# Turning the gate stage's rounded x by DMA transposes, and preparing down's weights beside the product maximum

## The chip, the cores and the metric

The kernel runs on one core of a Trainium2 chip. TensorE (PE) multiplies, and loads its weights beside that (PEld); VectorE (DVE), ScalarE (ACT) and GpSimd (POOL) work element by element; SyncE (SP) issues the DMAs. The metric is the device time of one execution in microseconds (us). Three runs of the kernel before gave a median of 4322.23 us (4318.01 to 4326.76).

## The reference

One decoder layer on x of 16 batches of 512 tokens with 512 features, each sublayer added to its input and normalised over the features:

```
x = layernorm(x + infini_attention(x))      # 16 heads of 32, segments of 64 tokens
x = layernorm(x + cross_attention(x, ctx))  # 77 context rows
x = layernorm(x + ffn(x))
```

The infini-attention walks over the segments of a batch and carries a memory M and a sum z:

```
sq, sk = elu(q) + 1, elu(k) + 1
A_mem  = sq @ M / (sq . z)
A_dot  = softmax(causal(q @ k.T / sqrt(dk))) @ v
A      = beta * A_mem + (1 - beta) * A_dot
M     += sk.T @ (v - sk @ M / (sk . z));  z += sum(sk)
```

The feed-forward part is quantised. act_qdq rounds a whole tensor to 16 bits by its own largest magnitude, so nothing that follows it can start before that maximum is known:

```
x    = act_qdq(x)
up   = act_qdq(x @ dequant(w_up).T)
gate = act_qdq(x @ dequant(w_gate).T)
gate = act_qdq(gate * round_u16(sigmoid(gate)))
o    = act_qdq(gate * up)
out  = o @ dequant(w_down).T       # weights: 4 bits, a scale for each 32 inputs
```

## The kernel before, in words

The program is written engine by engine: in each stage every engine has its own instruction list, and semaphores order them. The order of work on an engine is the order of the code; there is no planner. All DMAs go through SP's queue, in the order of its list. A stage is a block: the next one begins when all engines have finished it.

Precision: a float32 product is made of three products of rounded halves (hi*hi, hi*lo, lo*hi), each with 512 columns moving, accumulated in PSUM.

**Self-attention** (`self_phase`). A tile is 128 tokens, that is two segments; 64 tiles n. In a tile PE does, in this order: `turn_sk` (key features of the tile turned, by matmuls with the identity, 8 of them with 64 columns of weights), `scores` (a causal mask is added by 4 matmuls, then 32 small ones), `read_memory` for the first segment (4 matmuls with 128 columns of weights: in each, the segment's own 64 columns of one kind of feature beside 64 of the other), `turn_top`, `turn_o` (the tile before), a third of a projection of the next block (`item`, 12 matmuls), `write_memory`, `flipped_scores` (the scores again with keys on partitions, a transposed causal mask added first by 4 matmuls), `project_o`, `read_memory` for the second segment, `item`, `attend`, `write_memory`, `item`. ACT exponentiates the flipped scores into `p_t`, which `attend` reads. POOL adds the memory's part to the attention (L531) and raises variances to -1/2.

**Gate stage** (`gate_stage`). 16 blocks of 512 tokens, x rounded to 16 bits. A block: ACT rounds x into `x_int` (L1389), DVE makes it float32 again (L1425), PE turns it by 16 transposes into PSUM (L1365), ACT moves each quarter to `xt_int` (L1395), ACT and DVE split that into hi (L1399) and lo (L1429). Then 12 groups j of 12 matmuls; ACT evacuates each (L1414), DVE takes two maxima of it (L1440, L1441), and SP stores after each four groups (L1350). The turning of block b+1 stands between the groups of block b: on PE and ACT behind j = 4 to 7, hi behind j = 8, lo behind j = 9. PE may be 6 groups ahead of the evacuation. x of the next block is loaded (L1345) when ACT has rounded the present one, which on SP stands behind the last store of the block before.

**Up stage** (`up_stage`) is the same product with x already turned: the gate stage keeps `xt_int` in HBM (L1347) for it.

**Product maximum** (`product_top_stage`). 48 groups of 128x2048: SP loads up (float32) and the rounded silu (16 bits), ACT takes magnitudes of both (L1654, L1656), DVE multiplies and keeps the maximum (L1665). A ring of 6 groups is loaded ahead; at the end, the first two blocks are loaded once more into the buffers of the down stage (L1645, L1646).

**Down's weights** (`ffn_weights_stage`, for w_down): 12 pieces of 128x512: DVE finds scales, rounds, scales back; PE turns; ACT makes hi (L1276), DVE lo (L1210).

**Down stage** (`down_stage`). 64 tiles of 128 tokens, 36 matmuls each. A block's up and silu are loaded together, with one semaphore, four tiles before it begins (L1698, L1700); ACT rounds a block of up in one instruction (L1727) between two of the tiles.

Of the kernel before, what the change touches and what calls it, by code (L numbers as in the profile page):

```python
# [20 lines left out]
P = 128  # L21
D = 512
# [66 lines left out]
def self_phase(nc, ident, identb, x, x_t, x1, w, beta, NB):  # L89
# [9 lines left out]
    with ExitStack() as ctx:  # L99
# [13 lines left out]
        def fetch_x(sp, c):  # L113
# [7 lines left out]
        feat = sb("feat", [P, 2, K, 4 * S])  # L121
# [8 lines left out]
        tri, tri_t = sb("tri", [P, P], BF16), sb("tri_t", [P, P], BF16)  # L130
        causal, causal_t = sb("causal", [P, S], BF16), sb("causal_t", [P, S], BF16)
# [14 lines left out]
                   scored topped top_turned top_moved flipped exped mixed a_recd a_done a_added  # L146
# [9 lines left out]
        CONSTS_POOL, CONSTS_DVE = 8, 14  # L156
# [74 lines left out]
        def _(pe):  # L231
# [30 lines left out]
            def read_memory(n, g, c, t):  # L262
# [46 lines left out]
            def flipped_scores(n, u, t):  # L309
# [21 lines left out]
            def attend(n, c, u, t):  # L331

                pe.wait_ge(s["exped"], n * 2 + 2)
# [40 lines left out]
            def emit(b, u, first, last, more):  # L374
                for t in range(4):
# [127 lines left out]
        def _(pool):  # L503
            nc.gpsimd.memset(tri[:, :], 0.0).then_inc(s["pool_consts"], 1)
            nc.gpsimd.memset(tri_t[:, :], 0.0).then_inc(s["pool_consts"], 1)
            pool.wait_ge(s["pool_consts"], 2)
# [1578 lines left out]
```

## Time and profile before

| | |
|---|---|
| median of three runs | 4322.23 us |
| the profiled execution | 4314.66 us |
| its span | 4312.9 us |
| PE busy | 3772.2 us (87%) |
| PEld busy | 3056.5 us (71%) |
| DVE busy | 2602.3 us (60%) |
| ACT busy | 1655.8 us (38%) |
| POOL busy | 529.2 us (12%) |
| granted clock, mean | 0.944 |

The stages by their time in the span: self-attention to about 1478 us, cross-attention to 2273, weights of gate and up to 2350, gate to 2960, up to 3508, product maximum 3520 to 3710, down's weights to 3760, down to the end.

A row of a timeline gives start and duration in us, the engine, the line of the code, the tile written and those read, the shape, how many instructions were merged, and in brackets the idle time before it and what ended that. PE's matmuls are pipelined: the duration of one is longer than the distance to the next, so the cost of a group of them is read from its start to the start of the next group. In a float32 matmul outside of the hi/lo scheme each instruction of the program shows as two in the trace. A row of busy times gives a stretch, its length, and for each engine the busy time and the number of instructions; then the granted clock (1.00 is 2.4 GHz, 0.50 is 1.2 GHz), the busy share of the 16 DMA engines and GB/s. A row of waits gives who waited for whom, us in total, how often, and the longest.

### The profile page before, as it was taken

How to read it: one execution, taken by the hardware profiler on the slowest of the kernel's cores; microseconds unless marked ns; L12 is line 12 of the kernel's file. 1: busy time of each engine (PE TensorE's matmuls, PEld its weight loads, DVE VectorE, ACT ScalarE, POOL GpSimd, SP SyncE). 2: the span in 40 equal slices, each digit the busy share in tenths (PEclk: the TensorE clock that was granted, in tenths of full speed). 3: DMA queues.
4: the chain of work that ended last, by engine and by line, in shares of the span. 5: the costliest groups of instructions: out<-in, count | busy, mean ns of one | idle time of the engine just before them, and what ended most of it. 6: DMA issues, size and time to landing. Idle time of an engine off the chain costs nothing. (4 is left out here: it accounts for less than half of the span.)

```text
span 4312.9 us, 90868 instructions
## 1 busy us (share of the span) xinstructions
PE 3772.2 (87%) x38672; PEld 3056.5 (71%) x38672; DVE 2602.3 (60%) x4614; ACT 1655.8 (38%) x2002; POOL 529.2 (12%) x472
## 2 busy tenths in 40 slices
PE   6999999999999599999994999997999940199999
PEld 5777777777788477777772777776888840087887
DVE  3565565656565557767767444444666646666766
ACT  3332323332332233333332333333666669533332
POOL 0111111111111111111110000000111100011121
PEclk9999999999999799999995999998999975599999
DMA  2111111111110212222212333333767769645553
GB/s 74 37 34 39 42 37 37 36 45 33 37 37 27 88 49 82 69 67 78 70 60 88 121 119 132 128 126 151 261 252 259 260 262 417 263 190 193 195 205 139
DMA packets 158704, 521.64 MB, mean 121 GB/s; under 512 B 30608, under 2 KB 30608, under 8 KB 129680
## 3 DMA queue, kind: packets, MB, share of 16 engines
q1 hardware_dynamic: 158352, 516.50, 33.2%
q8 instruction: 276, 4.52, 0.4%
q14 instruction: 76, 0.62, 0.0%
HBM read 331.89 MB, written 184.55 MB: 120 GB/s over the span
## 5 line engine op out<-in xcount | busy, mean ns | idle before, releaser
L1535 PE MATMUL up_acc<-up_xt_hi,ffn_wu_hi 128*128 128x512 f32 x768 | 299.7, 390 | 24.5 <-DVE up_xt_lo L1588 24.5
L1744 PE MATMUL dn_acc<-ffn_wd_hi,dn_o_hi 128*128 128x512 f32 x768 | 301.5, 393 | 19.1 <-DVE dn_o_lo L1769 19.1
L1440 DVE TENSOR_REDUCE ffn_gate_max<-ga_stage 128x1 f32<-128x512 f32 x192 | 131.2, 683 | 306.6 <-ACT ga_stage L1414 306.6
L531 POOL TENSOR_TENSOR a_att<-a_att,a_m_out 64x512 f32<-64x512 f32 x128 | 163.8, 1280 | 1222.1 <-DVE a_att L638 1213.2
L1378 PE MATMUL ga_acc<-ga_xt_hi,ffn_wg_hi 128*128 128x512 f32 x768 | 308.8, 402 | 5.0 <-DVE ga_xt_lo L1429 5.0
L1378 PE MATMUL ga_acc<-ga_xt_hi,ffn_wg_lo 128*128 128x512 f32 x768 | 303.5, 395 | 0.0
L1378 PE MATMUL ga_acc<-ga_xt_lo,ffn_wg_hi 128*128 128x512 f32 x768 | 303.3, 395 | 0.0
L1744 PE MATMUL dn_acc<-ffn_wd_lo,dn_o_hi 128*128 128x512 f32 x768 | 300.6, 391 | 0.0
L1744 PE MATMUL dn_acc<-ffn_wd_hi,dn_o_lo 128*128 128x512 f32 x768 | 300.2, 391 | 0.0
L1535 PE MATMUL up_acc<-up_xt_lo,ffn_wu_hi 128*128 128x512 f32 x768 | 299.3, 390 | 0.0
L1535 PE MATMUL up_acc<-up_xt_hi,ffn_wu_lo 128*128 128x512 f32 x768 | 299.2, 390 | 0.0
L1414 ACT ACTIVATE ga_stage<-ga_acc,ffn_xs 128x512 f32<-128x512 f32 x192 | 127.4, 687 | 262.2 <-PE ga_acc L1378 262.2
L1268 PE MATMUL wd_w_psum<-ident,wd_w_deq 128*128 128x128 f32 x48 | 13.4, 435 | 241.4 <-DVE wd_w_deq L1241 241.4
L1567 ACT ACTIVATE up_stage<-up_acc,ffn_xs 128x512 f32<-128x512 f32 x192 | 132.6, 690 | 188.0 <-PE up_acc L1535 174.7
L1596 DVE TENSOR_REDUCE ffn_up_top<-up_stage 128x1 f32<-128x512 f32 x192 | 126.6, 681 | 127.9 <-ACT up_stage L1567 127.9
L1733 ACT ACTIVATE dn_o_hi<-dn_p_int 128x1536 fp32r<-128x1536 int16 x64 | 95.2, 1487 | 263.8 <-PE dn_acc L1744 208.6
L451 ACT ACTIVATE a_p_t<-a_score 64x1024 f32<-64x1024 f32 x128 | 130.8, 1022 | 155.6 <-PE a_score L327 154.1
L1535 PEld LDWEIGHTS up_acc<-up_xt_hi,ffn_wu_hi 128*128 128x128 f32 x768 | 144.5, 188 | 54.9 <-DVE up_xt_lo L1588 25.0
L1268 PEld LDWEIGHTS wd_w_psum<-ident,wd_w_deq 128*128 128x128 f32 x48 | 8.6, 217 | 246.2 <-DVE wd_w_deq L1241 246.2
L1744 PEld LDWEIGHTS dn_acc<-ffn_wd_hi,dn_o_hi 128*128 128x128 f32 x768 | 145.2, 189 | 51.9 <-DVE dn_o_lo L1769 21.6
L630 DVE TENSOR_TENSOR a_state<-a_mem,a_state 32x132 f32<-32x132 f32 x512 | 148.8, 291 | 54.0 <-PE a_mem L285 48.9
L1378 PEld LDWEIGHTS ga_acc<-ga_xt_hi,ffn_wg_hi 128*128 128x128 f32 x768 | 146.8, 191 | 34.2 <-DVE ga_xt_lo L1429 5.2
(289 smaller groups left out, 9682.1 us busy)
## 6 DMA issues: line engine op xcount, KB each, us to landing
gate<-ga_stage SPq DMA_DIRECT2D x48, 1024.0 KB, 3.9
up_g_in<-gate SPq DMA_DIRECT2D x48, 1024.0 KB, 6.9
up<-up_stage SPq DMA_DIRECT2D x48, 1024.0 KB, 4.8
pt_u_in<-up SPq DMA_DIRECT2D x48, 1024.0 KB, 18.7
ffn_u_in<-up SPq DMA_DIRECT2D x16, 3072.0 KB, 10.1
silu<-up_h_int SPq DMA_DIRECT2D x48, 512.0 KB, 2.6
pt_h_in<-silu SPq DMA_DIRECT2D x48, 512.0 KB, 19.6
ffn_h_in<-silu SPq DMA_DIRECT2D x16, 1536.0 KB, 13.8
```

The costliest lines, as they stand in the source:

```text
L451: nc.scalar.activation(p_t[rows, g, :, :], score[rows, :, K * S:2 * K * S], ACT.Exp, scale=SCALE).then_inc(s["exped"], 1)
L531: nc.gpsimd.tensor_tensor(att[rows, r, :], att[rows, r, :], m_out[rows, g, :, :].rearrange("p h w -> p (h w)"), ALU.add).then_inc(s["a_add ...
L630: ins = nc.vector.tensor_tensor(old, mem[rows, 0, 0:K * MW].rearrange("p (f w) -> p f w", f=K), old, ALU.add)
L1268: last = nc.tensor.transpose(w_psum[:, n % 2, k * P:(k + 1) * P], w_deq[:, n % 2, k * P:(k + 1) * P], ident[:, :])
L1378: mm = nc.tensor.matmul(acc[:, n % 6, :], w[:, k, j * P:(j + 1) * P], x[:, k, :], start=(k == 0 and m == 0), stop=(k == K - 1 and m == 2))
L1414: nc.scalar.activation(stage[:, j // 4, j % 4, :], acc[:, n % 6, :], ACT.Copy, scale=xs[:, 1:2]).then_inc(evacuated, 1)
L1440: nc.vector.tensor_reduce(gate_max[:, n:n + 1], stage[:, j // 4, j % 4, :], AX, ALU.max)
L1535: mm = nc.tensor.matmul(acc[:, n % 8, :], w[:, k, j * P:(j + 1) * P], x[:, k, :], start=(k == 0 and m == 0), stop=(k == K - 1 and m == 2))
L1567: nc.scalar.activation(stage[:, i % 4, j, :], acc[:, n % 8, :], ACT.Copy, scale=xs[:, 1:2]).then_inc(evacuated, 1)
L1596: nc.vector.tensor_reduce(up_top[:, n:n + 1], stage[:, i % 4, j, :], AX, ALU.max, apply_absolute_value=True).then_inc(topped, 1)
L1733: nc.scalar.activation(o_hi[:, n % 2, :, :], p_int[:, n % 2, :, :], ACT.Copy).then_inc(s["hi_done"], 1)
L1744: mm = nc.tensor.matmul(acc[:, n % 4, :], o[:, n % 2, j, :], w[:, j, :], start=(j == 0 and m == 0), stop=(j == J - 1 and m == 2))
```

## The change

In the gate stage, `x_int` has two buffers, and SP turns it by 16 DMAs with the transpose flag, each of 128x128 elements of 16 bits, straight into `xt_int`. They are issued in block b behind its first store, for block b+1; behind them the load of x of block b+2. PE's transposes, the float32 copy on DVE and the four moves on ACT are gone; PE may be 8 groups ahead; hi of the next block stands behind j = 9 and waits for the 16 DMAs.

Down's weights are prepared inside the product maximum: a piece for each three groups, with its steps spread over the three. The groups run over blocks 2 to 15, 0, 1, and are loaded straight into the buffers of the down stage, so that blocks 0 and 1 lie there at its start. In the down stage, up and silu have semaphores of their own, and up is loaded six tiles ahead.

In the self-attention, features of q and k stand in two halves of `feat`; `read_memory` uses 8 matmuls with 64 columns of weights; `turn_sk` is 4 transposes; `flipped_scores` adds no mask, and POOL sets the masked entries of `p_t` to zero behind the exponential (`mask`), for which `attend` waits; `turn_o` stands ahead of `turn_top`.

```diff
-        feat = sb("feat", [P, 2, K, 4 * S])
+        feat = sb("feat", [P, 2, K, 2, P])
...
-                cols = slice(2 * S, 4 * S) if g == 0 else slice(0, 2 * S)
+                cols = slice((1 - g) * S, (2 - g) * S)
                 for f in range(K):
-                    mm = nc.tensor.matmul(mem[:, f // 2, (f % 2) * HG * MW:(f % 2 + 1) * HG * MW], feat[:, t % 2, f, cols],
-                                          state[:, f, :], start=(f % 2 == 0), stop=(f % 2 == 1), skip_group_check=True)
+                    for j in range(2):
+                        rows = slice((g + j) % 2 * S, ((g + j) % 2 + 1) * S)
+                        mm = nc.tensor.matmul(mem[rows, f // 2, (f % 2) * HG * MW:(f % 2 + 1) * HG * MW], feat[:, t % 2, f, j, cols],
+                                              state[:, f, :], start=(f % 2 == 0), stop=(f % 2 == 1), skip_group_check=True)
                 mm.then_inc(s["mem_read"], 1)
...
-                for h in range(HG):
-                    nc.tensor.matmul(score[:, h, K * S:2 * K * S], identb[:, :], causal_t[:, :].unsqueeze(1).broadcast_to([P, K, S]),
-                                     start=True, stop=False, skip_group_check=True)
                 for f in range(K):
                     for g in range(2):
                         cols = slice(t * P + (1 - g) * S, t * P + (2 - g) * S)
                         for h in range(HG):
                             rows = slice(h * HW, (h + 1) * HW)
                             nc.tensor.matmul(score[(1 - g) * S:(2 - g) * S, h, (K + f) * S:(K + f + 1) * S], k_t[u][rows, f, cols], q_t[u][rows, f, cols],
-                                             start=False, stop=False, skip_group_check=True)
+                                             start=(f == 0), stop=False, skip_group_check=True)
...
-                pe.wait_ge(s["exped"], n * 2 + 2)
+                pe.wait_ge(s["masked"], n * 2 + 2)
...
-                    for g in range(2):
-                        mm = nc.tensor.matmul(ring[g * S:(g + 1) * S, bank, f * P:(f + 1) * P], feat[:, r, f, 3 * S * g:3 * S * g + S], ident[:, :],
-                                              start=True, stop=True, skip_group_check=True)
+                    mm = nc.tensor.transpose(ring[:, bank, f * P:(f + 1) * P], feat[:, r, f, 1, :], ident[:, :])
...
-                    turn_top(n)
                     if not (first and t == 0):
                         ring_free(b, t, "o", first, last)
                         turn_o(n - 1, 1 - r, 6 * t % 2)
+                    turn_top(n)
...
+            def mask(n):
+
+                for g in range(2):
+                    pool.wait_ge(s["exped"], n * 2 + g + 1)
+                    pool.sem_inc(s["exp_seen"], 1)
+                    keys = p_t[:, g, :, :].rearrange("p h (f e) -> p (h f) e", e=S)
+                    nc.gpsimd.affine_select(out=keys, in_=keys, compare_op=ALU.is_ge, fill=0.0, base=(1 - g) * S,
+                                            pattern=[[0, HG * K], [1, S]], channel_multiplier=-1).then_inc(s["masked"], 1)
...
+                    mask(n)
                     add_memory(n, t % 2)
...
+                    nc.vector.scalar_tensor_tensor(feat[:, r, :, j, :], src[:, :, cols], 0.0, f_exp[:, j, :, :], ALU.max, ALU.add).then_inc(s["feat_done"], 1)
...
-        x_int = sb("x_int", [P, 4, D], I16)
-        x_q = sb("x_q", [P, 4, D])
+        x_int = sb("x_int", [P, 2, T, D], I16)
...
-        acc = ctx.enter_context(nc.psum_tensor("ga_acc", [P, 6, TB], F32))
-        turn = ctx.enter_context(nc.psum_tensor("ga_turn", [P, 2, TB], F32))
-        x_rounded, x_ready = sem("x_rounded"), sem("x_ready")
-        turned, moved, hi_done, lo_done = sem("turned"), sem("moved"), sem("hi_done"), sem("lo_done")
+        acc = ctx.enter_context(nc.psum_tensor("ga_acc", [P, 8, TB], F32))
...
+            def load(b):
+                sp.wait_ge(x_rounded, b)
+                sp.dma_start(x_in[:, :, :], x2[b]).then_inc(x_loaded, 16)
+
+            def turn(b):
+                sp.wait_ge(x_rounded, b + 1)
+                if b >= 2:
+                    sp.wait_ge(lo_done, b - 1)
+                    sp.wait_ge(x_stored[b % 2], b // 2 * 16)
+                for k in range(K):
+                    for t in range(T):
+                        sp.dma_start(xt_int[:, b % 2, k, t * P:(t + 1) * P], x_int[:, b % 2, t, k * P:(k + 1) * P], transpose=True).then_inc(x_turned[b % 2], 16)
+
+            load(1)
+            turn(0)
             for b in range(NBLK):
-                if b + 1 < NBLK:
-                    sp.wait_ge(x_rounded, b + 1)
-                    sp.dma_start(x_in[:, :, :], x2[b + 1]).then_inc(x_loaded, 16)
-                sp.wait_ge(moved, b * K + K)
+                sp.wait_ge(x_turned[b % 2], (b // 2 + 1) * 16 * K * T)
                 sp.dma_start(xt_kept[b], xt_int[:, b % 2, :, :]).then_inc(x_stored[b % 2], 16)
                 for g in range(NG):
                     sp.wait_ge(topped, b * J + 4 * g + 4)
                     sp.dma_start(gate[b, :, 4 * g:4 * g + 4, :], stage[:, g, :, :]).then_inc(stored[g], 16)
+                    if g == 0 and b + 1 < NBLK:
+                        turn(b + 1)
+                    if g == 0 and b + 2 < NBLK:
+                        load(b + 2)
...
+                act.wait_ge(x_turned[b % 2], (b // 2 + 1) * 16 * K * T)
+                if b >= 2:
+                    act.wait_ge(products, (b - 1) * J)
                 nc.scalar.activation(xt_hi[b % 2][:, :, :], xt_int[:, b % 2, :, :], ACT.Copy).then_inc(hi_done, 1)
...
-                    if j in (4, 5, 6, 7) and more:
-                        move(b + 1, j - 4)
-                    if j == 8 and more:
+                    nc.scalar.activation(stage[:, j // 4, j % 4, :], acc[:, n % 8, :], ACT.Copy, scale=xs[:, 1:2]).then_inc(evacuated, 1)
+                    if j == 9 and more:
                         high(b + 1)
...
-            def float_x(b):
-                dve.wait_ge(x_rounded, b + 1)
-                wait(dve, turned, b * K)
-                nc.vector.tensor_copy(x_q[:, :, :], x_int[:, :, :]).then_inc(x_ready, 1)
...
-    R = 6
+    R = 2 * NG
+    K = D // P
+    G = D // QBLOCK
+    ORDER = [*range(2, NBLK), 0, 1]
+    STEPS = [(r, c) for r in range(w_down.shape[0]) for c in range(w_down.shape[2] // D)]
...
+        def slot(tiles, i):
+            return tiles[i // NG % 2][:, 4 * (i % NG):4 * (i % NG) + 4, :]
...
+                if i % 3 == 0 and i // 3 < W:
+                    load_w(i // 3)
...
+            for w in range(W):
+                pe.wait_ge(w_dequant, w + 1)
+                if w >= 2:
+                    pe.wait_ge(w_lo_done, w - 1)
+                for k in range(K):
+                    last = nc.tensor.transpose(w_psum[:, w % 2, k * P:(k + 1) * P], w_deq[:, w % 2, k * P:(k + 1) * P], ident[:, :])
+                last.then_inc(w_turned, 1)
...
+                if i % 3 == 2 and i >= 5 and i // 3 - 1 < W:
+                    high(i // 3 - 1)
...
+                w = i // 3
+                if i % 3 == 0 and 2 <= w < W + 2:
+                    low(w - 2)
+                if i % 3 == 1 and w < W:
+                    peak(w)
+                if i % 3 == 2 and w < W:
+                    quantise(w)
...
+                if n == 0 and NBLK > 2:
+                    load_u(2)
                 if n % 4 == 0 and 4 <= n < N - 4:
-                    load(n // 4 + 1)
+                    load_h(n // 4 + 1)
+                if n % 4 == 2 and n // 4 + 3 < NBLK:
+                    load_u(n // 4 + 3)
...
-                act.wait_ge(loaded[b % 2], b // 2 * 32 + 32)
                 if b >= 2:
+                    act.wait_ge(u_loaded[b % 2], b // 2 * 16)
                     act.wait_ge(s["rounded"], 4 * (b - 1))
...
-            ffn_weights_stage(nc, ident, [(w_down, wd_hi, wd_lo)], "wd", lambda sp: None)
-            down_params_stage(nc, ps, ms)
-            down_stage(nc, h_in, u_in, loaded, up, silu, x2, out, wd_hi, wd_lo, ms, NBLK)
+        down_params_stage(nc, ps, ms)
+        down_stage(nc, h_in, u_in, up, silu, x2, out, wd_hi, wd_lo, ms, NBLK)
```

PE in the self-attention, from the turning of the key features (`a_ring<-ident,a_feat`) over the mask, the scores and the memory read (`a_mem`) to the two small turns. Before:

```order
L347 MATMUL a_ring<-ident,a_feat 64x128 x8
L294 MATMUL a_score<-a_causal,identb 128x256 x4
L301 MATMUL a_score<-a_k_t,a_q_t 64x64 x32
L271 MATMUL a_mem<-a_state,a_feat 128x132 x4
L307 MATMUL a_score<-ident,a_top 128x128
L354 MATMUL a_ring<-ident,a_att 128x128 x4
```

The same place now:

```order
L345 MATMUL a_ring<-ident,a_feat 128x128 x4
L296 MATMUL a_score<-a_causal,identb 128x256 x4
L303 MATMUL a_score<-a_k_t,a_q_t 64x64 x32
L273 MATMUL a_mem<-a_state,a_feat 64x132 x8
L351 MATMUL a_ring<-ident,a_att 128x128 x4
L309 MATMUL a_score<-ident,a_top 128x128
```

Four full transposes stand where eight half ones stood, the memory read has twice the matmuls of half the width, and the turn of the attention (`a_att`) has moved ahead of that of the maxima (`a_top`).

SP at the start of the gate stage, in block 0 and the beginning of block 1. Before (`ffn_x_in` is the load of x, `x_t` the store of turned x, `gate` the store of results):

```order
L1340 UNCONDITIONAL_BRANCH
L1345 DMA ffn_x_in<-x 128x4x512
L1347 DMA x_t<-ga_xt_int 128x2048
L1350 DMA gate<-ga_stage 128x2048 x3
L1345 DMA ffn_x_in<-x 128x4x512
```

The same place now:

```order
L1335 UNCONDITIONAL_BRANCH
L1339 DMA ffn_x_in<-x 128x4x512
L1348 DMA_TRANSPOSE ga_xt_int<-ga_x_int 128x128 x16
L1354 DMA x_t<-ga_xt_int 128x2048
L1357 DMA gate<-ga_stage 128x2048
L1348 DMA_TRANSPOSE ga_xt_int<-ga_x_int 128x128 x16
L1339 DMA ffn_x_in<-x 128x4x512
L1357 DMA gate<-ga_stage 128x2048 x2
```

The turns of block 0 stand behind the load of x for block 1; those of each later block, and the load after them, stand between the first store of the block before and its other two.

## Rows read from the trace of the kernel before

**Rows 1.** Busy time by stretch: length, PE, PEld, DVE, ACT, POOL, clock, DMA, GB/s.
```profile
142.00:1400.00 1258.00, 1223.18 (x23322) 995.12 (x23323) 751.44 (x1747) 381.01 (x618) 185.30 (x186) 1.00 0.12 37
2360.20:2954.60 594.40, 564.45 (x2544) 462.21 (x2544) 289.01 (x412) 213.12 (x281) 0.00 (x0) 0.98 0.33 122
2979.50:3503.20 523.70, 523.68 (x2303) 433.52 (x2304) 337.43 (x302) 338.15 (x301) 94.62 (x48) 1.00 0.67 248
3524.90:3708.75 183.85, 0.00 (x0) 0.00 (x0) 110.40 (x96) 181.07 (x96) 0.00 (x0) 0.50 1.02 419
3710.20:3760.00 49.80, 13.39 (x48) 8.59 (x48) 31.89 (x72) 7.16 (x12) 0.00 (x0) 0.50 0.50 186
3772.00:4305.60 533.60, 528.10 (x2303) 435.12 (x2304) 355.33 (x441) 173.51 (x78) 102.37 (x63) 0.99 0.49 186
```

**Rows 2.** Waits of PE: us in total, times, longest.
```profile
PE ga_turn L1365 <- DVE ga_x_q L1425: 34.9, 15, 5.0
...
PE dn_acc L1744 <- DVE dn_o_lo L1769: 19.1, 6, 13.6
...
PE a_score L307 <- DVE a_top L602: 17.6, 64, 1.4
```

**Rows 3.** Timeline of PE in one tile of the self-attention: start, duration.
```profile
400.82 1.09 PE L347 MATMUL a_ring<-ident,a_feat 128*64 128x128 f32 x16
401.84 0.61 PE L294 MATMUL a_score<-a_causal,identb 128*128 128x256 bf16 x4
...
404.79 0.60 PE L354 MATMUL a_ring<-ident,a_att 128*128 128x128 f32 x4
405.14 0.48 PE L259 MATMUL a_ring<-a_wv_hi,a_xt_hi 128*128 128x512 f32 x1
...
408.44 0.61 PE L314 MATMUL a_score<-a_causal_t,identb 128*128 128x256 bf16 x4
408.98 0.85 PE L321 MATMUL a_score<-a_q_t,a_k_t 32*64 32x64 f32 x60
...
411.54 0.50 PE L361 MATMUL a_ring<-a_wo_hi,a_o_hi 128*128 128x512 f32 x1
...
414.44 1.06 PE L271 MATMUL a_mem<-a_state,a_feat 128*128 128x132 f32 x8
415.26 0.48 PE L259 MATMUL a_ring<-a_wv_hi,a_xt_hi 128*128 128x512 f32 x1
...
418.17 2.06 PE L338 MATMUL a_score<-a_v_n,a_p_t 128*64 128x33 f32 x64
```

**Rows 4.** Timeline: a select and a memset of POOL, the exponentials of that tile.
```profile
1.44 0.29 POOL L2001 TENSOR_SCALAR_AFFINE_SELECT ident<-ident 128x128 f32<-128x128 f32 x1 [0.51 <-POOL ident L1999]
...
26.47 1.80 POOL L512 MEMSET a_p_t<- 128x2048 f32 x1
...
411.64 2.07 ACT L451 ACTIVATE a_p_t<-a_score 64x1024 f32<-64x1024 f32 x2 [2.89 <-PE a_score L327]
```

**Rows 5.** Timeline of ACT and SP in the first gate block.
```profile
2348.46 2.00 ACT L1389 ACTIVATE ga_x_int<-ffn_x_in,ffn_xs 128x2048 int16<-128x2048 f32 x1 [1.02 <-PEq L1176]
...
2355.91 1.91 ACT L1399 ACTIVATE ga_xt_hi<-ga_xt_int 128x2048 fp32r<-128x2048 int16 x1
...
2373.65 0.69 ACT L1414 ACTIVATE ga_stage<-ga_acc,ffn_xs 128x512 f32<-128x512 f32 x1 [2.03 <-PE ga_acc L1378]
...
2375.68 24.04 SPq L1350 DMA_DIRECT2D gate<-ga_stage  x3
2399.76 0.43 SPq L1345 DMA_DIRECT2D ffn_x_in<-x  x1
2400.24 1.02 SPq L1347 DMA_DIRECT2D x_t<-ga_xt_int  x1
```

**Rows 6.** A DMA issue: operation, count, KB each, median us to landing.
```profile
x<-a_y SPq DMA_DIRECT2D x64, 256.0 KB, 2.1
```

**Rows 7.** Timeline of ACT, the hi part of a piece of down's weights.
```profile
3758.44 0.60 ACT L1276 ACTIVATE ffn_wd_hi<-wd_w_psum 128x512 fp32r<-128x512 f32 x1 [1.44 <-PE wd_w_psum L1268]
```

More of the change, by code:

```diff
@@ L589, in features @@
                     dve.wait_ge(s["f_floored"], n * 2 + j + 1)
-                    if j == 0:
-                        nc.vector.scalar_tensor_tensor(feat[:, r, :, S:3 * S], src[:, :, cols], 0.0, f_exp[:, 0, :, :], ALU.max, ALU.add).then_inc(s["feat_done"], 1)
-                    else:
-                        for g in range(2):
-                            ins = nc.vector.scalar_tensor_tensor(feat[:, r, :, 3 * S * g:3 * S * g + S], src[:, :, t * P + g * S:t * P + (g + 1) * S], 0.0,
-                                                                 f_exp[:, 1, :, g * S:(g + 1) * S], ALU.max, ALU.add)
-                        ins.then_inc(s["feat_done"], 1)
+                    nc.vector.scalar_tensor_tensor(feat[:, r, :, j, :], src[:, :, cols], 0.0, f_exp[:, j, :, :], ALU.max, ALU.add).then_inc(s["feat_done"], 1)
             def peaks(n):
@@ L1310, in _, with gate_stage @@
             nc.gpsimd.partition_all_reduce(total[:, :], part[:, :], P, RMAX).then_inc(everywhere, 1)
-def gate_stage(nc, ident, x_in, x_loaded, x2, gate, xt_kept, wg_hi, wg_lo, xs, gate_top, gate_max, NBLK):
+def gate_stage(nc, x_in, x_loaded, x2, gate, xt_kept, wg_hi, wg_lo, xs, gate_top, gate_max, NBLK):
     K = D // P
@@ L1317, in gate_stage @@
     NG = J // 4
+    T = TB // P
     with ExitStack() as ctx:
@@ L1357, in _ @@
         def _(pe):
-            def transposes(b, k):
-                n = b * K + k
-                if k == 0:
-                    pe.wait_ge(x_ready, b + 1)
-                if n >= 2:
-                    pe.wait_ge(moved, n - 1)
-                for t in range(4):
-                    last = nc.tensor.transpose(turn[:, k % 2, t * P:(t + 1) * P], x_q[:, t, k * P:(k + 1) * P], ident[:, :])
-                last.then_inc(turned, 1)
-            for k in range(K):
-                transposes(0, k)
             for b in range(NBLK):
@@ L1387, in round_x @@
                 act.wait_ge(x_loaded, b * 16 + 16)
-                wait(act, x_ready, b)
-                nc.scalar.activation(x_int[:, :, :], x_in[:, :, :], ACT.Copy, scale=xs[:, 2:3]).then_inc(x_rounded, 1)
-            def move(b, k):
-                act.wait_ge(turned, b * K + k + 1)
-                if b >= 2 and k == 0:
-                    act.wait_ge(x_stored[b % 2], b // 2 * 16)
-                nc.scalar.activation(xt_int[:, b % 2, k, :], turn[:, k % 2, :], ACT.Copy).then_inc(moved, 1)
+                if b >= 2:
+                    act.wait_ge(x_turned[b % 2], b // 2 * 16 * K * T)
+                nc.scalar.activation(x_int[:, b % 2, :, :], x_in[:, :, :], ACT.Copy, scale=xs[:, 2:3]).then_inc(x_rounded, 1)
             def high(b):
-                act.wait_ge(moved, b * K + K)
+                act.wait_ge(x_turned[b % 2], (b // 2 + 1) * 16 * K * T)
+                if b >= 2:
+                    act.wait_ge(products, (b - 1) * J)
                 nc.scalar.activation(xt_hi[b % 2][:, :, :], xt_int[:, b % 2, :, :], ACT.Copy).then_inc(hi_done, 1)
             round_x(0)
-            for k in range(K):
-                move(0, k)
             high(0)
@@ L1442, in _ @@
                                             apply_absolute_value=True).then_inc(topped, 1)
-                    if j == 9 and more:
+                    if j == 9 and b + 1 < NBLK:
                         low(b + 1)
@@ L1641, in _, with high @@
                     sp.wait_ge(h_ready, i - R + 1)
-                sp.dma_start(flat(u_in, i % R), group(up, i)).then_inc(u_loaded[i % R], 16)
-                sp.dma_start(flat(h_in, i % R), group(silu, i)).then_inc(h_loaded[i % R], 16)
-            for u in range(2):
-                sp.dma_start(u_kept[u][:, :, :], up[u]).then_inc(kept_loaded[u], 16)
-                sp.dma_start(h_kept[u][:, :, :], silu[u]).then_inc(kept_loaded[u], 16)
+                sp.dma_start(slot(u_in, i), group(up, i)).then_inc(u_loaded[i % R], 16)
+                sp.dma_start(slot(h_in, i), group(silu, i)).then_inc(h_loaded[i % R], 16)
+                if i % 3 == 0 and i // 3 < W:
+                    load_w(i // 3)
+        @block.tensor
+        def _(pe):
+            for w in range(W):
[5 more added lines that the diff above has]
+                last.then_inc(w_turned, 1)
         @block.scalar
         def _(act):
+            def high(w):
+                r, c = STEPS[w]
+                act.wait_ge(w_turned, w + 1)
+                nc.scalar.activation(wd_hi[:, c * K:(c + 1) * K, r * P:(r + 1) * P],
+                                     w_psum[:, w % 2, :].rearrange("p (k m) -> p k m", k=K), ACT.Copy).then_inc(w_hi_done, 1)
             for i in range(N):
@@ L1687, in down_stage @@
         acc = ctx.enter_context(nc.psum_tensor("dn_acc", [P, 4, D], F32))
+        u_loaded = [sem(f"u_loaded{u}") for u in range(2)]
+        h_loaded = [sem(f"h_loaded{u}") for u in range(2)]
         s = {n: sem(n) for n in "half_set u_rounded rounded hi_done lo_done products added stats stats_seen aggr var_done powed normed".split()}
```

104 lines of the change are left out of this document (66 added, 38 removed).

## Prediction

> **What bounds the kernel now.** The page was read first for busy time: PE is busy in 87% of the span, so the question is where the other 13% lies and where PE's busy time holds more than the multiplications. Then the windows, one stage after another [rows 1]. In the self-attention PE is busy in 1223.18 of 1258 us: every PE instruction taken away there shortens the stage, every one put in lengthens it. The gate and the up stage do the same product, 192 groups of 12 matmuls; up takes 523.7 us with PE never idle, gate 594.4. In the product maximum PE does nothing, and ACT is busy in 181.07 of 183.85 us. In the 49.8 us of down's weights no engine is busy for more than 31.89. Down does the same number of matmuls as up in 533.6 us. Third, PE's waits [rows 2], which say whom those idle times were spent on. Last the timelines [rows 3 to 5], for single steps.
>
> The sum is made against the profiled execution, 4314.66 us; the median of the runs is 7.6 us above it, which is added at the end.
>
> **Self-attention.** Costs on PE are distances from start to start [rows 3].
> - `turn_sk`: eight half turns, in 16 passes of the trace, from 400.82 to 401.84, 1.02 us. Four full transposes now; four such of the attention take 404.79 to 405.14, 0.35. Saved 0.67.
> - The transposed mask: four matmuls from 408.44 to 408.98. Saved 0.54.
> - PE's wait for `top` [rows 2], 17.6 us over 64 tiles, 0.28 each. `turn_o`, which needs nothing new, now stands ahead of it for 0.35 us and covers it. Saved 0.27, or nothing if that wait moves on.
> - `read_memory` costs more: it is 0.82 us (414.44 to 415.26, 8 passes) and becomes 16 passes of half the width. The nearest row is the old `turn_sk`: also 16 passes with 64 columns of weights, 128 columns moving, 1.02; with 132 moving 1.05. That is +0.23, twice a tile, +0.46.
>
> Sum per tile -0.67 - 0.54 - 0.27 + 0.46 = -1.02, times 64: -65 us. The ends: without the wait's share -48; if halves that write different rows ran side by side, each read would be about half of 1.05, and the term -132. DVE has one instruction fewer and waits more than it works; no term.
>
> The mask costs PE nothing if POOL is in time. The two exponentials stand one behind the other from 411.64 for 2.07 [rows 4], so the first mask can begin at 412.67. `attend` begins at 418.17 [rows 3], with a projection of PE between; it is what is queued behind the new wait, with the memory write and projections behind it. Two masks of M us each fit if 412.67 + 2M is at most about 418, M up to 2.65. A mask goes over 128 partitions and 1024 columns. Bounds for M: the memset of 2048 columns, 1.80 us, gives 0.9; the 128-column select, 0.29 [rows 4], taken eight times gives 2.32. Both fit, so nothing is put in; POOL's own work is 185.30 of 1258 us [rows 1], and 128 masks add at most 297.
>
> The Trainium skill ("TensorEngine Tiling (Array Packing)") describes small tiles of the array as able to work at once. The old `turn_sk` alternated between two such halves and took 1.02 / 16 = 0.064 us a pass of 128 columns [rows 3], a full pass and no half, so the trace does not bear it out here; by the rule the self-attention would give 66 us more.
>
> **Gate.** If turning costs PE nothing, the stage becomes like up: 594.4 - 523.7 = 70.7 us less. Of these 34.9 are waits for the float32 copy [rows 2]; the other 35.8 are 240 transposes, 0.15 each.
>
> Whether DMAs are in time depends on c, the time from one of the 16 turns of a block to the next. A group takes 523.7/192 = 2.73 us, a block 32.7. With a block's first matmul as zero: the first store waits for group 3, done at 10.9, and goes 2.03 us behind the start of its evacuation (2373.65 to 2375.68 [rows 5]), at 13.0. It takes SP 0.43, like the load that it issues alone; then 16c; then a landing, 2.1 [rows 6]. From the start of hi to the first matmul of a block it is 2360.20 - 2355.91 = 4.29 [rows 1, 5], so hi must start by 28.4; ACT itself comes to it at 28.0, past the evacuation of group 9 (10 x 2.73 and 0.69 [rows 5]). 13.0 + 0.43 + 16c + 2.1 = 28.4 gives c = 0.80 us: up to there all is hidden, beyond it each of 15 blocks is late by 16 (c - 0.80). Queued behind the turns on SP are the second store, which goes 1.3 us later than its group 7 allows and whose buffer is wanted a block later, and the load for the block after the next; neither is waited for.
>
> In block 0 nothing hides it: hi starts 2355.91 - 2350.46 = 5.45 us behind `x_int` now, and 0.43 + 16c + 2.1 afterwards. So the stage changes by -70.7 + (16c - 2.9) + 240 max(0, c - 0.80).
>
> No row shows a DMA that transposes. SP's issues are the nearest: 0.43 for one alone, 1.02 for one right behind another [rows 5]. The far end is that each turn waits until the one before has landed, 2.1 [rows 6]. 16 issues of 32 KB in a row lie between the two issue rows; I take the middle, c = 0.73: -70.7 + 8.8 = -62 us. Ends -67 (c = 0.43) and +272 (c = 2.1).
>
> The Trainium skill ("VectorE: DVE Perf Modes", "The three transpose paths") gives 1.309 us for a DMA transpose of 128x128 in bf16 against 0.390 on TensorE, and advises the DMA only away from TensorE's reach. The trace's 0.15 on PE is below its figure, and no run here shows the other. With 1.31 for c, an estimate from that page, the gate stage would be 70 us longer and the kernel about 4280.
>
> **Product maximum and down's weights.** The stretch of 49.8 us goes. ACT, the bound of what remains [rows 1], gets 12 pieces' hi at 0.60 [rows 7], +7.2. DVE's 31.89 beside its own 110.40 make 142 in some 191 us: hidden. DMAs are as full as ACT: 12 pieces of 256 KB are 3.1 MB, 7.5 us at 419 GB/s, side by side with ACT's 7.2, while the second load of blocks 0 and 1 goes. PE's turning of 13.39 us has nothing beside it. -49.8 + 7.2, about -42; ends -50 (ACT's 2.8 idle us and the reload absorb it) and -35 (both add).
>
> **Down.** 533.6 against 523.7. PE's waits for `o` are 19.1 us, 13.6 of them one wait [rows 2], the start. The other 5.5 come at blocks whose loads were late; with two more tiles' lead for up, -5; ends 0 and -8.
>
> **Sum.** -65 - 62 - 42 - 5 = -174: 4314.7 - 174 = 4140.7, and 4148 for the median of runs.
>
> **Rivals.**
> 1. The other side, slower: turns go one after another, c near 2.1. For it: each writes 128 partitions with 2-byte pieces, unlike any DMA of the trace. Against: the other DMAs overlap, 256 KB landing in 2.1 us [rows 6] would be 125 GB/s for one at a time, and the product maximum moves 419 [rows 1]. Gate +272, all +160: 4482. It decides alone: everything else gives -112, and the kernel is slower from 256c = 378, c = 1.475.
> 2. Turns are late without being serial, c about that of the slower issue, 1.02: gate -70.7 + 13.4 + 52.8 = -4, all -116, 4206. For it: 16 issues stand in a row, and 1.02 is the row for an issue behind another. The page's rule above is the dearer end of this case, with a third of its chance: no row bears it out, and none excludes it.
> 3. The masks are late: POOL's select over two-dimensional rows in place could go slower than the 128-column one per column. At M = 3.5 they end at 419.7, `attend` is 1.7 late, 64 times 109 us: 4257. Only from M = 4.0 on is the kernel slower. Against: both rows of POOL give less than 2.4.
>
> **Chances and range.** Forecast 0.58; rival 1 0.15; rival 2 0.18; rival 3 0.09. 0.2% of this kernel, 8.6 us, is what a measurement can tell from no change. Rivals 2 and 3 are faster too but for their tails (M over 4, c just below or over 1.475), which leaves faster 0.80, same 0.03, slower 0.17. The range goes down to 4090, for reads that partly overlap and c of 0.43, and up to 4340, which takes in rivals 2 and 3 and c up to 1.45 (gate -70.7 + 20.3 + 156 = +106, all -6, 4316, and 24 for masks a little late). The forecast's own range is 4090 to 4185.
>
> **What would show it.** Right: gate's matmuls from first to last in 524 to 530 us, PE not idle between blocks, SP's transposes at most 0.80 apart; a self-attention tile shorter by 1 us, POOL's masks 0.9 to 2.3 us, no wait of PE for them; the product maximum about 191 us and down right behind it; no gap in down at its blocks. Wrong: PE waiting for the lo of x at each block end, by 16 (c - 0.80), or at `attend` for POOL, or `read_memory` at 0.53 or over 1.2 us.

## The result, and the profile after

The changed kernel takes 4315.77 us (median of 20 runs, 4308.34 to 4329.41) against 4324.38 for the kernel before: a ratio of 0.9979, interval 0.9969 to 0.9988. It is 9 us faster; forecast were 174. The profiled execution, the quickest of the 20 (4308.34), has a span of 4306.6 us.

Busy time by stretch in the kernel after, in the columns of [rows 1]: self-attention, gate, up, product maximum with down's weights in it, down.

```profile
142.00:1340.00 1198.00, 1166.08 (x23266) 945.14 (x23265) 783.30 (x1689) 371.46 (x615) 338.07 (x297) 1.00 0.12 39
2319.60:2997.90 678.30, 561.49 (x2304) 456.38 (x2304) 275.98 (x397) 185.41 (x221) 0.00 (x0) 0.90 0.35 118
3022.00:3547.50 525.50, 525.30 (x2304) 434.46 (x2304) 334.83 (x303) 338.55 (x301) 98.44 (x48) 0.99 0.67 247
3568.00:3759.30 191.30, 13.38 (x48) 8.58 (x48) 143.22 (x166) 185.58 (x108) 0.00 (x0) 0.50 0.99 406
3775.50:4299.70 524.20, 524.20 (x2304) 433.58 (x2304) 355.38 (x441) 173.52 (x78) 122.76 (x63) 1.00 0.50 187
```

One row is out of line. The gate stage, 594.4 us before [rows 1], was to become like up; it takes 678.3. PE makes 240 fewer transposes in it and is busy for 561.49 us, hardly less than the 564.45 of before, and idle for 117. Its granted clock is 0.90, where up has 0.99. The other rows are where the forecast had them: the product maximum in 191.3 us, with ACT busy for 185.6 of it and the DMA engines at 0.99, down in 524.2 with PE never idle.

PE's waits after, and the one of ACT behind them, in the columns of [rows 2]:

```profile
PE ga_acc L1377 <- DVE ga_xt_lo L1414: 146.6, 16, 29.8
ACT ga_xt_hi L1393 <- DMA ga_xt_int<-ga_x_int: 145.0, 16, 21.9
...
PE dn_acc L1807 <- DVE dn_o_lo L1834: 56.6, 1, 56.6
...
PE a_score L309 <- DVE a_top L598: 2.7, 4, 2.1
...
PE a_score L337 <- POOL a_p_t L522: 0.4, 2, 0.2
```

The wait for the float32 copy (34.9 in [rows 2]) is gone, and in its place PE waits 146.6 us for lo, 16 times: 29.8 before block 0 and 7.8 on average before each of the other 15. Behind lo stands hi, and behind hi the DMAs that turn. In the self-attention the wait for `top` fell from 17.6 to 2.7, and `attend` waits for POOL's masks for 0.4 us in all. The 56.6 before down is the whole stretch from PE's last turn of a weight to the first product, through the end of the maximum; no further wait follows in down, where five did before.

SP's list in the middle of the gate stage after; then, in the same block, ACT's hi and the beginning of PE's next block.

```profile
2420.72 0.33 SPq L1357 DMA_DIRECT2D gate<-ga_stage  x1
2421.17 21.98 SPq L1348 DMA_TRANSPOSE ga_xt_int<-ga_x_int  x16
2443.20 0.57 SPq L1339 DMA_DIRECT2D ffn_x_in<-x  x1
2443.82 7.50 SPq L1357 DMA_DIRECT2D gate<-ga_stage  x2
2451.36 0.43 SPq L1354 DMA_DIRECT2D x_t<-ga_xt_int  x1
2464.74 0.33 SPq L1357 DMA_DIRECT2D gate<-ga_stage  x1
```

```profile
2404.91 0.80 PE L1377 MATMUL ga_acc<-ga_xt_hi,ffn_wg_hi 128*128 128x512 f32 x1 [7.82 <-DVE ga_xt_lo L1414]
...
2444.34 1.91 ACT L1393 ACTIVATE ga_xt_hi<-ga_xt_int 128x2048 fp32r<-128x2048 int16 x1 [8.64 <-DMA ga_xt_int<-ga_x_int]
...
2448.63 0.80 PE L1377 MATMUL ga_acc<-ga_xt_hi,ffn_wg_hi 128*128 128x512 f32 x1 [8.22 <-DVE ga_xt_lo L1414]
2449.22 0.63 PE L1377 MATMUL ga_acc<-ga_xt_lo,ffn_wg_hi 128*128 128x512 f32 x1
2449.65 0.63 PE L1377 MATMUL ga_acc<-ga_xt_hi,ffn_wg_lo 128*128 128x512 f32 x1
2450.08 0.63 PE L1377 MATMUL ga_acc<-ga_xt_hi,ffn_wg_hi 128*128 128x512 f32 x1
```

The block reads as one chain. From its first matmul at 2404.91 to the first store it is 15.8 us; 0.45 for that store; 16 turns in 21.98, that is c = 1.37; 1.2 until hi starts; 4.3 from hi to the next first matmul. Together 43.7 us, where 192 groups at up's pace would give 32.7 a block. The first of these terms was worked out as 13.0, and the last rows show why it is longer: after 8 us of idleness the matmuls start 0.43 us apart instead of 0.23, the lower clock. So the idle time delays the next block's first store, and with it the next turns.

All issues of turns together:

```profile
L1348 SPq DMA_TRANSPOSE ga_xt_int<-ga_x_int x256: 1093/1232/2336, 2293.8 to 2956.6; - x128
```

The three numbers are the shortest, the median and the longest in ns: one issue takes SP 1.23 us, and none less than 1.09. In block 0, where only the load of the next x stands ahead of them, 16 took 20.32 us, that is c = 1.27; in the other 15 blocks c is 1.32 to 1.39, on average 1.35.

### The profile page after: what moved, and what is told of

Same layout as the page of the kernel before. It is cut to its first block and busy times, and to the rows that moved or that the text cites. A ratio compares the mean times of both kernels' runs of the same rounds, so it can differ in the third digit from the quotient of the medians.

```text
span 4306.6 us, 90750 instructions
## 1 busy us (share of the span) xinstructions
PE 3705.6 (86%) x38416; PEld 2996.4 (70%) x38416; DVE 2622.2 (61%) x4532; ACT 1614.7 (37%) x1938; POOL 728.7 (17%) x598
## 2 busy tenths in 40 slices
DMA packets 199088, 520.61 MB, mean 121 GB/s; under 512 B 71504, under 2 KB 71504, under 8 KB 170576
## 5 line engine op out<-in xcount | busy, mean ns | idle before, releaser
L1377 PE MATMUL ga_acc<-ga_xt_hi,ffn_wg_hi 128*128 128x512 f32 x768 | 316.1, 412 | 146.6 <-DVE ga_xt_lo L1414 146.6
L1807 PE MATMUL dn_acc<-ffn_wd_hi,dn_o_hi 128*128 128x512 f32 x768 | 299.6, 390 | 56.6 <-DVE dn_o_lo L1834 56.6
L1377 PE MATMUL ga_acc<-ga_xt_lo,ffn_wg_hi 128*128 128x512 f32 x768 | 312.1, 406 | 0.0
L522 POOL TENSOR_SCALAR_AFFINE_SELECT a_p_t<-a_p_t 128x1024 f32<-128x1024 f32 x128 | 174.5, 1386 | 593.3 <-ACT a_p_t L448 593.3
L1817 POOL TENSOR_TENSOR dn_rstd<-dn_var,dn_half 128x1 f32<-128x1 f32 x64 | 123.3, 1927 | 414.1 <-DVE dn_var L1848 414.1
L1377 PEld LDWEIGHTS ga_acc<-ga_xt_lo,ffn_wg_hi 128*128 128x128 f32 x768 | 153.2, 199 | 32.4
```

The source lines that it names most:

```text
L522: nc.gpsimd.affine_select(out=keys, in_=keys, compare_op=ALU.is_ge, fill=0.0, base=(1 - g) * S, pattern=[[0, HG * K], [1, S]], channel_mul ...
L1377: mm = nc.tensor.matmul(acc[:, n % 8, :], w[:, k, j * P:(j + 1) * P], x[:, k, :], start=(k == 0 and m == 0), stop=(k == K - 1 and m == 2))
L1807: mm = nc.tensor.matmul(acc[:, n % 4, :], o[:, n % 2, j, :], w[:, j, :], start=(j == 0 and m == 0), stop=(j == J - 1 and m == 2))
L1817: nc.gpsimd.tensor_tensor(rstd[:, n % 2, :], var[:, n % 2, :], half[:, :], ALU.pow).then_inc(s["powed"], 1)
```

## The experiments

Theory A: SP takes about 1.3 us for the issue of each turn, whatever it moves; the chain of store, turns, hi and lo is then longer than a block, PE idles, and the idle time is paid again through the clock. Theory B: the transfers are slow, since they share the DMA engines with stores. Theory C: the new parts of the kernel disturb each other, and the gate stage is only where it shows.

**The old gate stage in the changed kernel.** `gate_stage` is that of before; all else is the changed kernel.

```diff
-                gate_stage(nc, x_in, x_loaded, x2, gate, xt_kept, ...)
+                gate_stage(nc, ident, x_in, x_loaded, x2, gate, xt_kept, ...)
```

> Changed kernel with the gate stage of before (turns by PE); self-attention, product maximum and down stay changed. Theory A (SP spends about 1.3 us on each turn's issue, so hi and lo of a block come late, and the gate stage alone gave back what the other parts won): matmuls of the gate stage take 594 us again instead of 678, its first one comes 16 us earlier, total about 4215 (4205 to 4225). Theory C (the new parts disturb each other and the gate stage only shows it): total stays within 30 us of 4316.

4219.34 us against 4320.58, ratio 0.9754 (0.9733 to 0.9776). The gate stage is back at its old length and clock:

```profile
2323.80:2922.20 598.40, 568.00 (x2544) 464.87 (x2544) 289.06 (x412) 213.35 (x281) 0.00 (x0) 0.98 0.33 121
```

C falls: without the turns by DMA the other parts keep 101 us, and the new gate stage costs some 93 of them.

**The same turns, earlier.** x is loaded and rounded a block further ahead, and the 16 turns stand at the beginning of a block, ahead of its first store.

```diff
+            load(2)
...
                 sp.dma_start(xt_kept[b], xt_int[:, b % 2, :, :]).then_inc(x_stored[b % 2], 16)
+                if b + 1 < NBLK:
+                    turn(b + 1)
...
-                    if g == 0 and b + 1 < NBLK:
-                        turn(b + 1)
-                    if g == 0 and b + 2 < NBLK:
-                        load(b + 2)
+                    if g == 0 and b + 3 < NBLK:
+                        load(b + 3)
...
+            round_x(1)
...
-                    if j == 1 and more:
-                        round_x(b + 1)
+                    if j == 1 and b + 2 < NBLK:
+                        round_x(b + 2)
```

> The same 16 turns of a block, issued at the start of the block before instead of behind its first store, with x rounded and loaded one block further ahead. Theory A: 16 turns of 1.35 us end 22 us into a block of 32.7, so all hides: gate's matmuls 524 to 532 us, PE idle only before block 0, total about 4166. Theory B (a turn is slow because its transfer shares the DMA engines with the stores of results and of turned x): now the turned x's store lies right ahead of the turns, their spacing grows past 1.4 us, and the gate stage stays above 620 us.

4165.12 us, ratio 0.9643 (0.9626 to 0.9660). The gate stage in this kernel, PE's wait in it, and SP's list in one block:

```profile
2328.60:2852.50 523.90, 523.90 (x2304) 433.35 (x2304) 277.35 (x397) 185.53 (x220) 0.00 (x0) 1.00 0.45 152
```

```profile
PE ga_acc L1378 <- DVE ga_xt_lo L1416: 29.8, 1, 29.8
```

```profile
2430.66 0.43 SPq L1355 DMA_DIRECT2D x_t<-ga_xt_int  x1
2431.20 23.18 SPq L1348 DMA_TRANSPOSE ga_xt_int<-ga_x_int  x16
2454.43 0.58 SPq L1360 DMA_DIRECT2D gate<-ga_stage  x1
```

The turns are no faster (1.45 us apart in this block), and the loss between the blocks is gone: PE busy for 523.90 of 523.90 us. One wait is left, before block 0. With the turns as dear as before, their place alone made the difference: in the changed kernel 22 us of SP stand behind an event 15 to 16 us into a block, which at up's pace has 32.7. B was right in one thing, that the spacing grows where the store of turned x lies ahead, and wrong in what follows from it.

**Half the turns.** From block 2 on, 8 turns a block.

```diff
-                    for t in range(T):
+                    for t in range(T if b < 2 else T // 2):
```

> From block 2 on only 8 of a block's 16 turns are made (the rest of the turned x keeps old values). Theory A: the turns end 11 us earlier, at about 25 us of a block, ahead of the evacuation of group 9: PE idle only before blocks 0 and 1, gate's matmuls about 535 us, total about 4175, spacing of the turns unchanged near 1.35 us. Theory B: fewer transfers, so spacing falls under 1.2 us.

4172.83 us in one execution, gate stage and PE's wait below; the other half of the turned x keeps old values. PE waited twice, before blocks 0 and 1. The median issue is 1.233 us, against 1.232: with half the transfers each costs the same.

```profile
2327.90:2862.60 534.70, 527.31 (x2304) 435.62 (x2304) 277.25 (x397) 187.23 (x221) 0.00 (x0) 0.99 0.41 143
```

```profile
PE ga_acc L1380 <- DVE ga_xt_lo L1417: 37.2, 2, 29.9
```

**Half the size.** 32 turns of 64 tokens instead of 16 of 128.

```diff
-                        sp.dma_start(xt_int[:, b % 2, k, t * P:(t + 1) * P], x_int[:, b % 2, t, k * P:(k + 1) * P], transpose=True)...
+                        for h in range(0, P, P // 2):
+                            sp.dma_start(xt_int[:, b % 2, k, t * P + h:t * P + h + P // 2], x_int[h:h + P // 2, b % 2, t, k * P:(k + 1) * P], transpose=True)...
```

> Changed kernel with 32 turns of 64 tokens a block instead of 16 of 128. If an issue has a fixed price (theory A1), each still takes SP about 1.3 us: 32 x 1.35 = 43 us a block, PE idle some 29 us a block, gate's matmuls about 1000 us, total about 4650. If the price goes by size (A2), each takes about 0.65 us, and gate and total stay near 678 and 4316.

4648.47 us in one execution, where 4650 was expected of a fixed price. The issues, one block's list, and the stage:

```profile
L1349 SPq DMA_TRANSPOSE ga_xt_int<-ga_x_int x512: 1088/1228/3020, 2310.7 to 3295.4; - x171
```

```profile
2499.31 41.80 SPq L1349 DMA_TRANSPOSE ga_xt_int<-ga_x_int  x32
```

```profile
2356.70:3337.70 981.00, 560.06 (x2304) 455.50 (x2304) 275.91 (x397) 185.42 (x221) 0.00 (x0) 0.78 0.25 82
```

A turn of half the size takes SP 1.228 us, of the full size 1.232. It moves half the bytes, and it moves them in 96 packets instead of 160: the profiles count 30544 packets under 512 B with the old gate stage, 71504 in the changed kernel with its 256 turns, and 79696 here with 512. So the price goes neither by bytes nor by packets but by issue. (A half turn still writes 128 partitions; whether an issue that writes fewer is cheaper was not tried.) B falls here: the DMA engines are busy for 0.25 of this stage, against 0.35 in the changed kernel, and an issue is no cheaper.

**Filling PE's idle time.** In the changed kernel, at the end of a block PE makes 30 matmuls into a bank that nobody reads; results have 7 banks.

```diff
+    FILL = 30
...
-                            mm = nc.tensor.matmul(acc[:, n % 8, :], w[:, k, j * P:(j + 1) * P], x[:, k, :],
+                            mm = nc.tensor.matmul(acc[:, n % 7, :], w[:, k, j * P:(j + 1) * P], x[:, k, :],
...
+                if b + 1 < NBLK:
+                    for _ in range(FILL):
+                        nc.tensor.matmul(acc[:, 7, :], wg_hi[:, 0, 0:P], xt_hi[b % 2][:, 0, :], start=True, stop=True)
```

> While PE would wait for lo at the end of a block it does 30 matmuls into a bank that nobody reads (30 x 0.227 = 6.8 us of the 7.8); results have 7 banks instead of 8. Theory A with the clock as a second price (each idle stretch is followed by matmuls at the lower of the two clocks, some 2.5 us a block): granted clock near 1.00 throughout, first store of a block at 13 instead of 15.8 us, gate's matmuls about 640 us instead of 678, total about 4278. Rival (the slow beginning of a block has another cause than the idle time): 678 and 4316 within 8.

4287.50 us, ratio 0.9911 (0.9891 to 0.9931).

```profile
2333.10:2982.30 649.20, 631.83 (x2754) 517.83 (x2754) 275.90 (x397) 185.38 (x221) 0.00 (x0) 1.00 0.37 123
```

```profile
PE ga_acc L1378 <- DVE ga_xt_lo L1418: 47.2, 16, 29.8
```

With work that serves nothing the stage is 29 us shorter and its clock 1.00. So the clock is a price of its own. That 29 came and not 38 is a miss of the expectation, which took all that PE was busy beyond up's pace (561.49 - 523.9 = 37.6) as won. In the traces a block's first store comes 13.25 us behind its first matmul with the filling, and 14.6 to 16.1, on average 15.5, without: some 2.3 us a block are won, not 2.5. Block 0, which has no filling ahead of it, wins nothing (16.07), and the turns of the other blocks happened to take 0.16 us a block longer than in the changed kernel.

**The other two parts alone.** First the kernel before with `self_phase` of the changed one, then the kernel before with its `product_top_stage` and `down_stage`.

```diff
-        feat = sb("feat", [P, 2, K, 4 * S])
+        feat = sb("feat", [P, 2, K, 2, P])
...
-                pe.wait_ge(s["exped"], n * 2 + 2)
+                pe.wait_ge(s["masked"], n * 2 + 2)
...
```

> Kernel before with the changed self-attention alone. Prediction's term -65; by the trace of the changed kernel the stage went from 1440.4 to 1382.9 us, -57; by that of the run with the old gate stage to 1400, -40. Expected total 4320 - 50 = 4270 (4255 to 4285). Rival: the new order helps only beside the other parts, then within 15 us of before.

```diff
-def product_top_stage(nc, up, silu, ms, prod_top, h_kept, u_kept, kept_loaded, NBLK):
+def product_top_stage(nc, ident, up, silu, ms, prod_top, h_in, u_in, w_down, wd_hi, wd_lo, NBLK):
...
-def down_stage(nc, h_in, u_in, loaded, up, silu, x2, out, wd_hi, wd_lo, ms, NBLK):
+def down_stage(nc, h_in, u_in, up, silu, x2, out, wd_hi, wd_lo, ms, NBLK):
...
```

> Kernel before with the changed product maximum (with down's weights in it) and down stage alone. Prediction's terms -42 and -5; the traces gave -40.5 and -9.7: total about 4320 - 50 = 4270 (4260 to 4280). With the run before, the sum of the parts: -50 - 50 = -100, which is what the run with the old gate stage showed (-101).

4272.82 us against 4317.26, ratio 0.9895 (0.9868 to 0.9922), 44 us; and 4268.68, ratio 0.9880 (0.9854 to 0.9905), 49 us. Together 93, beside the 101 of both at once; the difference of 8 lies within the intervals. The self-attention is the less steady of the two: the causal mask of the last tile starts this long after the first in the kernel before, after, and with the old gate stage (start of first to last, us):

```profile
L294 PE MATMUL a_score<-a_causal,identb x256: 269/273/283, 68.1 to 1447.3; 128*128 128x256 bf16 x128
```

```profile
L296 PE MATMUL a_score<-a_causal,identb x256: 269/273/273, 66.0 to 1387.6; 128*128 128x256 bf16 x128
```

```profile
L296 PE MATMUL a_score<-a_causal,identb x256: 269/273/273, 66.0 to 1404.5; 128*128 128x256 bf16 x128
```

That is 58 us less in one execution and 41 in another of the same code. Over all eight profiled executions with this self-attention and single masks it is 41 to 59 us less, 51 on average; the timed runs give 44.

**Masks made dearer.** Each mask three times in a row, each of them waiting for the one before it.

```diff
-                    nc.gpsimd.affine_select(out=keys, in_=keys, ...)
+                    for i in range(3):
+                        ...
+                        nc.gpsimd.affine_select(out=keys, in_=keys, ...)
```

> Changed kernel with each mask done three times in a row (the same zeros again). In the trace of the changed kernel a tile's two masks of 1.39 us stand from 399.92 to 402.17 and attend begins at 405.54: 3.4 us of cover. Six of them take 8.3 us and end at 408.3, so attend is 2.8 us late in each of 64 tiles: PE waits some 180 us for POOL, total about 4495 (4465 to 4525). Rival (POOL's queue has so much to spare, or attend's place is set by another engine, that even this hides): within 20 us of 4316.

4612.65 us in one execution, 297 more than the changed kernel, not 180; the causal masks of the first and the last tile lie 1617.5 us apart, 296 more than the 1321.6 of above. PE's wait is about what was expected, but the clock fell to 0.90 in the whole stage:

```profile
PE a_score L337 <- POOL a_p_t L526: 152.2, 61, 5.6
```

```profile
142.00:1640.00 1498.00, 1331.74 (x24015) 1075.55 (x24020) 819.80 (x1743) 382.99 (x635) 624.18 (x539) 0.90 0.10 32
```

It shows that the cover of the mask ends between one and three times its length, and it repeats what the gate stage showed: idle time of PE costs more than its length, here nearly twice. That all the rest (297 - 152) is the clock's is argued from the row and is not shown: the wait was not filled.

**Block 0 turned among the weights.** On top of the early turns, block 0 of x is loaded and rounded at the start of the weights of gate and up, and one turn stands ahead of each weight load from the fifth on. In the code `first` loads block 0 of x, `rounds` makes its `x_int`, and `between` issues one of its turns.

```diff
+            first(sp)
             for n, (src, hi, lo, r, c) in enumerate(steps):
                 if n >= 4:
+                    between(sp, n - 4)
                     sp.wait_ge(rounded, n - 3)
...
+            rounds(act)
```

> The kernel with early turns, and in addition block 0 rounded at the start of the weights of gate and up and turned there, one turn behind each weight load (turns of 1.3 us under pieces of 2.6 us). Theory A: PE's wait before block 0 falls from 29.8 us to about 6, everything else as with early turns: total 4165 - 24 = 4141 (4133 to 4150). Rival: turns between the weight loads hold the loads up, the weights' stage of 62 us grows by 16 x 1.3 = 21, and nothing is won (4165).

4148.18 us, ratio 0.9602 (0.9578 to 0.9627), the fastest version here. SP's list in the weights stage, and PE's wait before block 0:

```profile
2246.33 1.09 SPq L1905 DMA_TRANSPOSE ga_xt_int<-ga_x_int  x1
2248.57 0.33 SPq L1199 DMA_DIRECT2D wgu_w_in<-in_w_gate  x1
2248.95 1.09 SPq L1905 DMA_TRANSPOSE ga_xt_int<-ga_x_int  x1
```

```profile
PE ga_acc L1375 <- DVE ga_xt_lo L1412: 5.9, 1, 5.9
```

The wait fell from 29.8 to 5.9 us. A piece of weights takes 2.6 us, and a turn and a load of 1.5 together fit beneath it. Against the early turns alone the medians differ by 17 us where 24 were expected. The wait itself fell by 23.9, but PE's waits in the weights stage grew by 3.9 (52.8 to 56.7 us); the two kernels were also timed on different chips.

## Why the prediction was wrong, step by step

- **Gate: the failing step is the size of c.** The path that the formula follows is the one that came: store, 16 turns, landing, hi. But c was taken as 0.73, the middle of two rows of plain issues (0.43 and 1.02 in [rows 5]), under the threshold of 0.80. Measured are 1.27 in block 0 and 1.32 to 1.39 in the others. Neither row was of the operation in question, and a value in the middle between two rows of another operation lay on the good side of a threshold that it stood next to. The forecast's own formula gives +85 us for c = 1.37; measured are +100: 84 in the stage, and 16 ahead of it, where from the start of `x_int` to the first matmul it is 28.2 us (2291.4 to 2319.6) instead of 11.7 [rows 1, 5]. The clock and the landing (below) close the stage's part: with the average c of 1.35 the formula has -70.7 + 132 = +61 there, the lower clock adds 37.6 and the shorter landing takes 14 off, which makes 85.

```profile
L1387 ACT ACTIVATE ga_x_int<-ffn_x_in,ffn_xs x16: 1990/1992/2002, 2291.4 to 2926.4; 128x2048 int16<-128x2048 f32 x16
```

- **The dearer end of rival 2.** The Trainium skill ("VectorE: DVE Perf Modes", "The three transpose paths") has 1.309 us for a DMA transpose of 128x128. The trace agrees with it as the time from one turn to the next, 1.27 in block 0 and 1.35 in the others; from issue to landing one turn takes 2.4 us. The prediction quoted the figure, and with it the right side of the threshold, at a third of rival 2's chance. Its estimate of 4280 with that figure is 36 us under the measured time; the lower clock is missing in it, and the self-attention won less than forecast. The Trainium skill ("VectorE: DVE Perf Modes", "Rules for kernel authors") advises TensorE where the result may lie in PSUM. In this kernel that holds for the order of the change (4219 us with PE's transposes, 4316 with the turns), but with the turns issued early the DMA beats PE by some 54 us (4165).
- **The landing was too dear.** 2.1 us were put between the last turn and hi; it is 1.2. That took about 14 us off the 15 blocks' lateness.
- **The clock was left out.** The prediction put this term at nothing without a reason: idle time of PE was priced at its length. In the gate stage 117 us of it (146.6 - 29.8) came with 37.6 us more of busy time at the lower clock; filling it gave back 29.
- **Rival 2** was the mechanism that came (turns late, one issue behind the other). They are not serial by landing, as rival 1 had it: one starts each 1.35 us and lands 2.4 after its issue. It was priced at 1.02 and so at -116 instead of -9.
- **Self-attention:** forecast -65, timed -44 alone, -58 between the two profiles, -51 on average over eight. The memory read of 16 passes takes 1.05 as forecast, and the mask is gone from PE. The four full transposes of the keys take 0.44 where 0.35 was forecast [rows 3]. PE after, in the turn of the keys, the scores and the memory read:

```profile
410.77 0.60 PE L345 MATMUL a_ring<-ident,a_feat 128*128 128x128 f32 x4
411.21 0.60 PE L296 MATMUL a_score<-a_causal,identb 128*128 128x256 bf16 x4
411.74 0.91 PE L303 MATMUL a_score<-a_k_t,a_q_t 32*64 32x64 f32 x64
412.58 1.12 PE L273 MATMUL a_mem<-a_state,a_feat 128*64 128x132 f32 x16
413.63 0.66 PE L351 MATMUL a_ring<-ident,a_att 128*128 128x128 f32 x4
414.12 0.27 PE L309 MATMUL a_score<-ident,a_top 128*128 128x128 f32 x1
```

The row of `a_att` takes 0.49 to the next start where 0.35 stood before: what follows it has changed. These two are 0.23 us dearer a tile than the sum had them, some 15 us over 64 tiles, an estimate from this one tile. Halves of the memory read did not run side by side (1.05, not half of it).
- **Masks:** 1.39 us on average, inside the bounds 0.9 and 2.32 [rows 4], and hidden; three times that is not.

```profile
L522 POOL TENSOR_SCALAR_AFFINE_SELECT a_p_t<-a_p_t 128x1024 f32<-128x1024 f32 x128 | 174.5, 1386 | 593.3 <-ACT a_p_t L448 593.3
```

- **Product maximum and down:** forecast -42 and -5. From the end of up's matmuls to the first of down's it was 268.8 us (3503.2 to 3772.0 [rows 1]) and is 228.0 (3547.5 to 3775.5), -40.8; down 533.6 to 524.2, -9.4.

## What to carry to other kernels

Count the DMAs that one queue has to issue between an event and the one who waits for it, and price each at what its own kind takes to issue; where the kind is not in the trace, keep both sides of the threshold as cases and don't let an average choose. When transfers are late, first ask whether they may start earlier: with the same 16 turns at the beginning of the block instead of behind its first store, the kernel takes 4165 us instead of 4316. Price a wait of TensorE above its length where the clock falls with it.

## What the runs showed of the hardware

- The issue of a transposing DMA takes SP 1.23 us (median), for 128x128 elements of 16 bits and for 64x128 alike, against 0.33 to 0.57 for plain ones in the same list. Back to back the whole ones come 1.27 to 1.45 apart, and one lands 2.4 us after its issue. Between the loads of weights, one at a time, an issue takes 1.09 (median).
- 32 KB every 1.35 us is 24 GB/s. The Trainium skill ("Advanced Engine Details and Errata", "X-Bar Transpose (TRN2)") calls such transfers as fast as regular ones; for single tiles of this size the measurement says otherwise, since the issue is what takes the time: the product maximum moves 406 GB/s in plain transfers of 256 KB and more. Neither a plain transfer of 32 KB between two buffers on the chip nor a larger turn was tried.
- After waits of 8 us PE resumes with matmuls 0.43 us apart, the lower of its two clocks, before it returns to 0.23. With the waits filled by useless matmuls the mean granted clock of the gate stage is 1.00 instead of 0.90.
